# Quantised x and ctx as bytes inside fp16 words, with a row-sum correction matmul

## The diff under test

ScalarE writes each quantised value of x and ctx as an unsigned byte into the low half of a 16-bit word whose high half was set to 0x64 once, so that the word read as fp16 is 1024 + q. The second passes on VectorE and GpSimd are gone. ScalarE scales all of x, a tile of 2048 columns at a time, and its copy of the transposed x takes 1152 off instead of 128. The offset of ctx (1024 plus its zero point) leaves in fp32 accumulation: 16 matmuls give the row sums of quantised x, ScalarE and VectorE split them into a high and a low fp16 part, and one matmul per chunk and tile takes offset times row sum off. GpSimd sets the 0x64 halves with two memsets at the start. The block for a zero point off the middle is left with the terms of x's zero point. On VectorE 11, 4, 8, 9 and 5 selection steps stand between the start and the adds of the last chunk. ScalarE makes the leaves of unit 5 and the high part of unit 3 at earlier places.

```diff
+TOP = 1024.0
+TOP_WORD = float(np.array([0x64006400], np.int32).view(np.float32)[0])
+QUAD = 32
 BIT0_AFTER = (1, 5, 9)
-CENTRES_AFTER = {(2, 1): ((1, 2), (1, 3)), (2, 2): ((2, 0), (2, 1)), (2, 4): ((2, 2),), (2, 5): ((2, 3),),
-                 (3, 2): ((3, 0), (3, 1)), (3, 4): ((3, 3),)}
 POOL_ROWS = (6, 7)
-ACT_SCALES = (0, 2, 4)
 PAIRS = ((0, 1), (2, 3))
-POOL_CENTRES = [piece for pieces in CENTRES_AFTER.values() for piece in pieces]
...
-        q2_int = area[:, 32 * 256:].bitcast(I16).rearrange("p (s k n) -> p s k n", s=2, k=KT)
+        q2_bytes = area[:, 32 * 256:].bitcast(U8).rearrange("p (s k n b) -> p s k n b", s=2, k=KT, b=2)
...
-        rowq_int = area[:, 48 * 256:].bitcast(I16).rearrange("p (s n) -> p s n", s=HALVES)
+        rowq_bytes = area[:, 48 * 256:].bitcast(U8).rearrange("p (t n b) -> p t n b", t=NT, b=2)
...
-        c1k = sb("c1k", [P, 2, P], F16)
-        c2m = sb("c2m", [P, 2, NC], F16)
+        cz = sb("cz", [P, NC], F16)
+        r_hl = sb("r_hl", [P, NC], F16)
...
+            for s in (1, 0):
+                pool.memset(area[:, (32 + 16 * s) * 256:(48 + 16 * s) * 256].bitcast(F32), TOP_WORD).then_inc(tops_set, 1)
...
-                for a, i in enumerate(pool_leaves(n)):
+                for i in pool_leaves(n):
                     leaf_made(n, i)
-                    for c, j in CENTRES_AFTER.get((n, a), ()):
-                        ctx_centre(c, j)
-            def ctx_centre(c, j):
-                pool.wait_ge(ctx_scaled, PIECES * c + j + 1)
-                G.tensor_scalar(q2_piece(q2, c, j), q2_bytes(c, j), 1.0, -MID, ALU.mult, ALU.add).then_inc(q2_ready[1][j], 1)
-            def scale(n):
-                t, h = n // 2, n % 2
-                G.tensor_scalar(rowq_int[:, n], xs[:, t, h * UI:(h + 1) * UI], lq[:, 0, t:t + 1], lq[:, 1, t:t + 1],
-                                ALU.mult, ALU.add).then_inc(row_scaled[1], 1)
...
-                for m, c in ((c1m, C1), (c2m, C2)):
-                    width = m.shape[2]
-                    G.tensor_scalar(m[:, 0], ones[:, 0:width], der[:, c:c + 1], None, ALU.mult).then_inc(cm_hi, 1)
+                G.tensor_scalar(c1m[:, 0], ones[:, 0:P], der[:, C1:C1 + 1], 0.0, ALU.mult, ALU.add).then_inc(cm_hi, 1)
+                G.tensor_scalar(cz[:, :], ones[:, :], der[:, CZ:CZ + 1], 0.0, ALU.mult, ALU.add).then_inc(cm_hi, 1)
                 pool.wait_ge(cm_hi, 2)
-                for m, c in ((c1m, C1), (c2m, C2)):
-                    G.tensor_scalar(m[:, 1], m[:, 0], -1.0, der[:, c:c + 1], ALU.mult, ALU.add).then_inc(cm_hi, 1)
-                pool.wait_ge(cm_hi, 4)
-                G.tensor_scalar(c1k[:, :, :], c1m[:, :, :], float(KT), None, ALU.mult).then_inc(cm_ready, 1)
+                G.tensor_scalar(c1m[:, 1], c1m[:, 0], -1.0, der[:, C1:C1 + 1], ALU.mult, ALU.add).then_inc(cm_ready, 1)
             pool.wait_ge(lut_ready, 1)
             leaves(0)
-            pool.wait_ge(ln_ready, 1)
-            scale(1)
-            scale(3)
             zero_points()
-            pool.wait_ge(ln_ready, 2)
-            scale(5)
-            scale(6)
-            scale(7)
             leaves(1)
...
-            def scale(n):
-                t, h = n // 2, n % 2
-                A.activation(rowq_int[:, n], xs[:, t, h * UI:(h + 1) * UI], ACT.Identity, bias=lq[:, 1, t:t + 1],
-                             scale=lq[:, 0, t:t + 1]).then_inc(row_scaled[0], 1)
+            def scale(t):
+                act.wait_ge(tops_set, 1)
+                act.wait_ge(ln_ready, t // 2 + 1)
+                A.activation(rowq_bytes[:, t, :, 0], xs[:, t], ACT.Relu, bias=lq[:, 1, t:t + 1],
+                             scale=lq[:, 0, t:t + 1]).then_inc(row_scaled, 1)
             def q1_copy(n):
                 t, h = n // 2, n % 2
                 act.wait_ge(q1_full, n + 1)
                 A.activation(q1T[:, t, 8 * h:8 * h + 8].rearrange("p k m -> p (k m)"), acc_half[:, n % BANKS], ACT.Copy,
-                             bias=-MID).then_inc(q1_out, 1)
+                             bias=-(MID + TOP)).then_inc(q1_out, 1)
+            def r_high():
+                act.wait_ge(r_full, 1)
+                A.activation(r_hl[:, :], tp[:, 0], ACT.Identity, bias=der[:, KC1:KC1 + 1]).then_inc(r_hi, 1)
...
-                quantized = q2_bytes(c, j) if (c, j) in POOL_CENTRES else q2_piece(q2_int, c, j)
-                A.activation(quantized, ctx_piece(j), ACT.Relu, bias=par[:, Z2:Z2 + 1], scale=der[:, RS2:RS2 + 1]).then_inc(ctx_scaled, 1)
+                act.wait_ge(tops_set, 2)
+                A.activation(q2_bytes[:, c % 2, j * KP:(j + 1) * KP, :, 0], ctx_st[:, j], ACT.Relu, bias=par[:, Z2:Z2 + 1],
+                             scale=der[:, RS2:RS2 + 1]).then_inc(ctx_scaled, 1)
...
             leaves(0)
             root(1, slice(0, 2))
-            act.wait_ge(ln_ready, 1)
             scale(0)
-            scale(2)
+            scale(1)
             q1_copy(0)
             q1_copy(1)
             root(2, slice(2, 4))
             ctx_scale(0, 0)
-            act.wait_ge(ln_ready, 2)
-            scale(4)
+            scale(2)
+            scale(3)
             for n in range(2, HALVES):
                 q1_copy(n)
             ctx_scale(0, 1)
             leaves(1)
             ctx_scale(0, 2)
+            r_high()
             ctx_scale(0, 3)
...
             leaves(4)
+            w_high(3)
             x1_square(CH - 1, PAIRS[0])
             root(3, slice(0, 2))
             n_rows(0)
             n_rows(1)
+            leaves(5)
             w_copy(2)
-            w_high(3)
             x1_square(CH - 1, PAIRS[1])
             n_high(0)
             root(4, slice(2, 4))
             n_rows(2)
-            leaves(5)
             n_high(1)
...
+            step(V.tensor_scalar(col(CZ), par[:, Z2:Z2 + 1], TOP, -1.0 / QUAD, ALU.add, ALU.mult))
             a = step(V.tensor_tensor(col(SS), par[:, S1:S1 + 1], par[:, S2:S2 + 1], ALU.mult))
             after(a)
-            step(V.tensor_tensor(col(CC1), col(C1), col(C1), ALU.mult))
-            a = step(V.tensor_tensor(col(CC2), col(C2), col(C2), ALU.mult))
-            after(a)
-            a = step(V.tensor_tensor(col(CC1), col(CC1), col(CC2), ALU.add))
+            step(V.tensor_scalar(col(KC1), col(C1), float(D), None, ALU.mult))
+            a = step(V.tensor_tensor(col(CC1), col(C1), col(C1), ALU.mult))
...
-            def q1_clip(n):
-                by = n not in ACT_SCALES
-                dve.wait_ge(row_scaled[by], sum((m not in ACT_SCALES) == by for m in range(n + 1)))
-                V.tensor_scalar(rowq[:, n], rowq_int[:, n], 0.0, 255.0, ALU.max, ALU.min).then_inc(row_clipped, 1)
-            def ctx_centre(c, j):
-                dve.wait_ge(ctx_scaled, PIECES * c + j + 1)
-                V.tensor_scalar(q2_piece(q2, c, j), q2_piece(q2_int, c, j), 255.0, -MID, ALU.min, ALU.add).then_inc(q2_ready[0][j], 1)
+            def r_low():
+                dve.wait_ge(cm_hi, 2)
+                for q in (QUAD, 3 * QUAD):
+                    rows = slice(q, q + QUAD)
+                    V.tensor_scalar(cz[rows, :], cz[rows, :], -1.0, der[rows, CZ:CZ + 1], ALU.mult, ALU.add).then_inc(cz_lo, 1)
+                dve.wait_ge(r_hi, 1)
+                low = slice(2 * QUAD, P)
+                V.scalar_tensor_tensor(r_hl[low, :], tp[low, 0], der[low, KC1:KC1 + 1], r_hl[low, :], ALU.add, ALU.subtract).then_inc(r_lo, 1)
...
             x_stats(2)
-            for n in range(4):
-                q1_clip(n)
             x_stats(3)
             normal_q1(2, slice(2, 4))
-            some(1)
-            q1_clip(4)
-            q1_clip(5)
-            ctx_centre(0, 0)
-            q1_clip(6)
-            some(1)
-            q1_clip(7)
-            some(5)
-            ctx_centre(0, 1)
-            some(1)
-            ctx_centre(0, 2)
-            some(1)
-            ctx_centre(0, 3)
-            some(3)
-            ctx_centre(1, 0)
-            for t in range(NT):
-                x1_add(0, t)
-            ctx_centre(1, 1)
-            some(2)
+            some(11)
+            r_low()
+            some(4)
+            x1_chunk(0)
             dve.wait_ge(bias_in, 16)
             step(V.tensor_scalar(ro[:, 1], bia[:, :], col(TF), None, ALU.mult))
-            some(1)
-            some(4)
+            some(8)
             x1_chunk(1)
-            some(8)
-            ctx_centre(3, 2)
-            some(1)
+            some(9)
             x1_chunk(2)
-            some(4)
+            some(5)
             for n, pair in enumerate(PAIRS):
...
-                pe.wait_ge(row_clipped, n + 1)
+                pe.wait_ge(row_scaled, n // 2 + 1)
...
+            def row_sums():
+                for k in range(KT):
+                    last = T.matmul(tp[:, 0], ones[:, 0:P], q1T[:, :, k], start=k == 0, stop=k == KT - 1)
+                last.then_inc(r_full, 1)
             def off_middle(s, tiles):
                 for t in tiles:
                     for e in range(2):
                         for k in range(KT):
```

(28 more changed lines are left out.)

## The computation

```python
def fake_quant(x, scale, zp):
    q = jnp.clip(jnp.round(x / scale + zp), 0.0, 255.0)
    return (q - zp) * scale
...
# dequant_kbit: bit planes give an index, the index picks from a table per output row
x = x + jnp.tanh(g_xattn[0]) * jnp.matmul(fake_quant(_layernorm(x), s1, z1), fake_quant(ctx_4096, s2, z2))
x = x + jnp.tanh(g_ffn[0]) * (_layernorm(x) @ dequant_kbit(qweight, lut, bit).T + bias)
```

## The kernel as it stood

| | us |
|---|---|
| three timed runs | 262.37, 262.42, 263.59 |
| profiled execution, span of its slowest core (core 2) | 263.2 |
| profiled execution, spans of the eight cores | 255.7 to 263.2 |
| busy in that span: VectorE | 232.5 (88%) |
| busy: TensorE (matmul) | 194.2 (74%) |
| busy: GpSimd | 192.1 (73%) |
| busy: ScalarE | 171.8 (65%) |

### One profiled run, no edit

How to read it: one execution, slowest core, us unless ns; L and a number is a source line. 1 busy time by engine, 2 the same in 40 slices (tenths; PEclk the granted TensorE clock), 3 DMA queues, 4 the chain that set the end, 5 groups by cost and what they waited for, 6 DMA issues and landing times.

```text
span 263.2 us, 3075 instructions; the slowest of 8 cores (255.7 to 263.2 us)
## 1 busy us (share of the span) xinstructions
PE 194.2 (74%) x1056; PEld 102.7 (39%) x1056; DVE 232.5 (88%) x328; ACT 171.8 (65%) x189; POOL 192.1 (73%) x145
## 2 busy tenths in 40 slices
PE   0004279599499599944769992997995699988694
PEld 0004234245144344533654642553551345543351
DVE  4689699669989969899999999999999999999951
ACT  2315989679959953387896569578644774929430
POOL 2769689859958987047737568999919999899700
PEclk9999658979979979985598997799999689999799
DMA  4999959999980100000000001010100101001111
GB/s 94 306 321 313 294 198 242 310 318 335 301 261 0 42 5 2 4 0 0 0 2 0 2 0 40 0 44 0 41 2 0 40 0 40 2 0 40 40 42 40
DMA packets 13510, 24.50 MB, mean 93 GB/s; under 512 B 2736, under 2 KB 3760, under 8 KB 12976
## 3 DMA queue, kind: packets, MB, share of 16 engines
q1 hardware_dynamic: 13488, 24.19, 29.8%
HBM read 22.09 MB, written 2.10 MB: 92 GB/s over the span
## 4 chain that ended last, share of the span: by engine, by line
DVE 42%; PE 28%; issue 15%; POOL 6%; DMA 4%; ACT 3%; SPq 1%; DVEq 0%; ACTq 0%
DVE leaf L661 24%; PE acc L898 21%; DMA xs<-x 4%; DVE b L627 3%; DVE mk L640 3%; POOL leaf L309 3%; DVE area L754 3%; DVE st L691 3%; POOL w_hl L302 2%; PE acc L916 1%; POOL area L326 1%; PE acc L918 1%; PE acc L917 1%; PE tp L843 1%; ACT unread L433 1%
## 5 line engine op out<-in xcount | busy, mean ns | idle before, releaser
L661 DVE COPY_PREDICATED leaf<-mk,leaf 128x1024 f32<-128x1024 uint8 (+1 forms) x119 | 142.7, 1241 | 2.2 <-issue 0.3
L309 POOL TENSOR_SCALAR leaf<-b,lutd,lut 128x1024 f32<-128x1024 uint8 x91 | 117.7, 1302 | 30.9 <-DVE leaf L661 23.9
L898 PE MATMUL acc<-area,q_area 128*128 128x512 f16 x256 | 63.6, 414 | 10.4 <-issue 9.2
L399 ACT ACTIVATE leaf<-b,lut,lutd 128x1024 f32<-128x1024 uint8 x37 | 43.6, 1235 | 12.5 <-DVE leaf L661 7.8
L302 POOL TENSOR_TENSOR w_hl<-leaf,w_hl 128x1024 f16<-128x1024 f32 (+1 forms) x17 | 33.7, 1983 | 16.3 <-ACT w_hl L450 16.3
L898 PEld LDWEIGHTS acc<-area,q_area 128*128 128x128 f16 x256 | 26.5, 105 | 46.1 <-issue 20.1
L424 ACT ACTIVATE area<-area,par,der 128x2048 uint8<-128x2048 f32 (+1 forms) x16 | 32.8, 2086 | 5.2 <-PE acc L898 3.0
L450 ACT ACTIVATE w_hl<-leaf 128x1024 f16<-128x1024 f32 (+1 forms) x18 | 17.1, 958 | 22.6 <-DVE leaf L661 22.6
L843 PE MATMUL tp<-ident,w_hl 128*128 128x128 f16 x256 | 20.1, 239 | 15.5 <-POOL w_hl L302 15.5
L828 PE MATMUL acc<-ident,area 128*128 128x128 f16 x64 | 7.2, 303 | 28.2 <-DVE area L718 28.2
L916 PE MATMUL acc<-area 128*128 128x512 f16 x64 | 26.0, 406 | 1.1 <-ACT area L441 0.7
(11 more groups left out here) (88 smaller groups left out, 227.0 us busy)
## 6 DMA issues: line engine op xcount, KB each, us to landing
area<-ctx SPq DMA_DIRECT2D x16, 1024.0 KB, 11.0
xs<-x SPq DMA_DIRECT2D x4, 1024.0 KB, 12.5
out<-q_area SPq DMA_DIRECT2D x8, 256.0 KB, 2.0
qw<-planes SPq DMA_DIRECT2D x4, 256.0 KB, 3.4
lut<-lut SPq DMA_DIRECT2D x1, 64.0 KB, 4.0
par<-par SPq DMA_DIRECT2D x1, 3.0 KB, 3.0
bia<-bias SPq DMA_DIRECT2D x1, 4.0 KB, 15.4
```

The lines of the kernel that those rows point to most:

```text
L309: G.tensor_scalar(leaf[:, i], b0_bytes(n), lutd[:, n // 2, i:i + 1], lut[:, n // 2, 2 * i:2 * i + 1], ALU.mult, ALU.add).then_inc(pool_lea ...
L399: A.activation(first_leaf(n) if i == 0 else leaf[:, i], b0_bytes(n), ACT.Identity, bias=lut[:, n // 2, 2 * i:2 * i + 1], scale=lutd[:, n / ...
L661: V.copy_predicated(L[dst][:, part], mk_bytes[:, bit - 1, part], L[src][:, part]).then_inc(selected, 1)
L898: last = T.matmul(acc[:, t], q1T[:, t, k], q2[:, c % 2, k], start=k == 0, stop=k == KT - 1)
```

## On the chip

Run time went up by 1.6%.

The changed kernel takes 267.82 us (median; 267.60 to 268.55) against 263.00 us for the kernel before, timed on the same chip. The ratio is 1.0164, with an interval of 1.0117 to 1.0212: slower by 1.6%, about 4.3 us by the ratio and 4.8 us by the medians. Forecast were 257.5 us and a range that ended at 265.

The account below looks back on a forecast made before the run. The prediction took TensorE to set the pace between 36.5 and 112 us and VectorE behind it. Terms of -5.0 us (VectorE) and -0.2 us (TensorE) gave -5.2 us; it forecast 257.5 us, range 253.5 to 265.

Parts of the forecast that it names:

- ScalarE's wait for the row sums stays hidden behind TensorE: ScalarE waits before scaling the rest of chunk 0 and chunk 1, holding back ctx loads; expected hidden, no size given.
- Four selections ahead of the last adds save 5.0 us: VectorE: 37 selection steps instead of 33 ahead of the last chunk's adds, four at 1.24 us: -5.0 us.
- Most of the 11.6 us of second passes turns into waiting: VectorE loses eight clips (3.9 us) and seven centring passes (7.7 us), but mostly waits for TensorE instead.
- 32 matmuls cost 8.0 us of TensorE, the gaps give 9.2 back, so its stage ends where it did: TensorE, first product: +8.0 us for added matmuls, +1.0 for a later start, -9.2 for three gaps gone: -0.2 us.
- The start: TensorE starts later, as ScalarE scales all of x in four passes and copies q1 behind them: estimated +1 us.
- The strongest case for slower: TensorE's gaps stay, a jump costing the same at any length; stage ends 9 us later, kernel about 266 us.

## Afterwards

### Why the prediction was wrong

The main cause of the slowdown is one instruction of ScalarE in a bad place. It reads the row sums in program order ahead of the last ctx piece of chunk 0, and TensorE makes the sums only behind half of chunk 0. ScalarE stood idle for 7.5 us, from 43.5 to 51.1 us. With only that instruction moved behind three ctx passes and the high part of unit 0 (the first of the two fp16 parts of its weights), the kernel took 261.2 us, 0.9875 of the kernel before (0.9818 to 0.9931), where the changed kernel had 1.0164 (1.0117 to 1.0212). VectorE still stood 7.8 us on the sums in that run. With VectorE alone let past its wait, and ScalarE held, the kernel took 267.7 us on the same chip, ratio 1.0129. Moving the row-sum matmuls ahead of chunk 0 gave 0.988.

How 7.5 us on an engine that isn't the fullest reached the end is read in the trace of the changed kernel. The high part of unit 0 started at 53.6 us instead of 43.5, and GpSimd, which waits for it before it makes the leaves of unit 2, stood idle for 14.1 us. The loads of ctx wait for ScalarE to free the staging buffer, so the DMA rate fell from 235 to 133 GB/s between 36.5 and 52.5 us, and later pieces came late. The high part of unit 1, behind them in ScalarE's order, went from 71.1 to 79.9 us. These are GpSimd's timeline of the changed kernel, then ScalarE's of the changed kernel and of the kernel before:

```profile
54.75 2.14 POOL L296 TENSOR_TENSOR w_hl<-leaf,w_hl 128x1024 f16<-128x1024 f32 x1 [14.13 <-ACT w_hl L427]
```

```profile
79.93 1.04 ACT L427 ACTIVATE w_hl<-leaf 128x1024 f16<-128x1024 f32 x1
```

```profile
71.09 1.04 ACT L450 ACTIVATE w_hl<-leaf 128x1024 f16<-128x1024 f32 x1
```

This start divides all eight kernels, by the medians of the cores: it lies at 80.3 to 80.6 us in the three in which ScalarE stands on the sums for long, and at 72.4 to 74.1 us in the five in which it waits 1.5 us for them or not at all. The first three took 1.0096 to 1.0164 of the kernel before, the others 1 or less. ScalarE's leaf of unit 3 follows it, and VectorE waited 3.3 us for that, 1.8 us for GpSimd's next leaf, and 4.2 and 2.1 us again in unit 4. VectorE's timeline of the changed kernel shows it:

```profile
85.22 3.96 DVE L636 COPY_PREDICATED leaf<-mk,leaf 128x1024 f32<-128x1024 uint8 x3 [3.34 <-ACT leaf L370]
90.97 5.18 DVE L636 COPY_PREDICATED leaf<-mk,leaf 128x1024 f32<-128x1024 uint8 x4 [1.79 <-POOL leaf L303]
...
103.91 3.97 DVE L636 COPY_PREDICATED leaf<-mk,leaf 128x1024 f32<-128x1024 uint8 x3 [4.23 <-ACT leaf L370]
109.95 1.31 DVE L636 COPY_PREDICATED leaf<-mk,leaf 128x1024 f32<-128x1024 uint8 x1 [2.07 <-POOL leaf L303]
```

In the weight stage VectorE is busy 43.3 of 44.0 us, so what it waited before can't be made up there: the mask of the last unit started 4.2 us later (242.6 against 238.4 us, medians of the cores), and the kernel ended 4.3 to 4.8 us later. The links of this chain are read from the traces; what the experiments show by themselves is its start, ScalarE's place in line, and its end, the time. It is not the only path: with the schedule of before put back, VectorE waited only 2.1 us for leaves, and the kernel with the late sums was still slower than the one with the early sums (1.0096 against 0.997). There GpSimd, late behind ScalarE, made leaves beside the short operations of the second norm of the first two tiles, which took 4.9 us in place of 2.6.

Point by point:

- **"ScalarE's wait for the row sums stays hidden behind TensorE": wrong, and this step turned the sign.** It was seen, and weighed against the wrong engine. TensorE did not wait for it; the selections did, through GpSimd, the loads and ScalarE's own leaves. Both runs without that wait land 2.8% below the changed kernel (0.988 and 0.9875 against 1.0164). With this step right, the rest of the sum would have given the right side: 261.2 us was measured with the wait gone (0.988 of the kernel before, on a chip on which that took 265.3), where the forecast of 257.5 us was 0.981 of it.
- **"Four selections ahead of the last adds save 5.0 us": right in direction as far as shown, half the size.** With the sums early, this schedule against that of before gave 0.988 against 0.997, about 2.4 us, with intervals that just overlap. By the traces the rest went into waits for leaves. On the cores of the profiles, VectorE waited 9.1 us for TensorE at the adds with the new schedule and 16.4 us with that of before, but 9.2 us for leaves in place of 2.1. In unit 4, ahead of the last adds, it waited 1.60 us for a leaf that ScalarE makes only behind its squares of chunk 2, and 0.53 and 2.05 us for leaves of GpSimd. The short operations of the second norm do not explain it. Those of the first two tiles took 6.3 us with the new schedule and 2.6 with that of before, but those of the last two took 2.3 and 6.7, so both together took 8.6 and 9.3 us (medians of the cores).
- **"Most of the 11.6 us of second passes turns into waiting": right.** VectorE's busy time fell by 10.0 us (232.5 to 222.5), and even with ScalarE's wait gone the kernel gained about 3.2 us, the new schedule included. With the sums early and the schedule of before, which leaves mainly the second passes as a gain, the ratio was 0.997 (0.9925 to 1.0015), not shown to differ from 1.
- **"32 matmuls cost 8.0 us of TensorE, the gaps give 9.2 back, so its stage ends where it did": right about the end, partly by luck, and it mattered less than thought.** The matmuls took 0.216 us each, 6.9 us in all. Two of the three gaps went and one of 2.65 us stayed, 6.6 us back. The start was 2.0 us later (38.49 against 36.53), not 1. That is +2.3 us where -0.2 was forecast. Yet on the core of the profile TensorE ended chunk 2 at 94.4 us, where VectorE's wait for the last tile of it had ended at 97.1 before; the medians of the eight cores are 94.7 and 94.8. On that core the granted clock was 1.00, 1.00 and 0.91 in the three stretches from 36.5 to 91.7 us, and 0.82, 0.93 and 0.91 before, which no term of the sum had. TensorE also did not set the pace to the end of its stage: on all eight cores of the changed kernel it stood 2.5 us on VectorE's adds behind chunk 2. And with the whole offset path left out the kernel took 261.2 us all the same (ratio 0.9853), and TensorE stood 6.1 us on those adds. (The terms add up to -5.2 us, so 257.2 and not 257.5 us; nothing hangs on it.)
- **The strongest case for slower named the wrong mechanism.** Its 266 us lay near the measured 267.8 by luck: it came from gaps that stay, and 6.6 of their 9.2 us went.

### What to carry to other kernels

When an engine is given a new wait, list what stands behind it in that engine's own order, and follow each item to its reader, not only to the engine that bounds the stage: a late copy here held a second engine, the loads, and the leaves for which a third then waited. Such an instruction goes behind all that is ready before its data, or its data is made earlier; both left every engine its work here and were worth 2.8%. A cost that shows up in one place is to be counted in all of them: the short operations of the second norm got 3.7 us dearer for the first two tiles with the new schedule, and 4.4 us cheaper for the last two. And a marker such as "the adds of the last chunk come 9 us earlier" says nothing while work moved past it: measure at a point with the same work ahead of it in both kernels.

### What the runs showed of the hardware

- **Short VectorE operations beside GpSimd.** In the second norm of the first two tiles, VectorE's operations on 128x2 elements take 0.16 us while GpSimd is idle and about 1.1 us while it makes leaves of 1.2 us each, where they read two tensors. These are VectorE's and GpSimd's timelines of the changed kernel:

```profile
114.44 1.12 DVE L717 TENSOR_TENSOR shift<-mv,shift 128x2 f32<-128x2 f32 x1
115.60 1.15 DVE L718 TENSOR_TENSOR shift<-shift 128x2 f32<-128x2 f32 x1
116.78 1.15 DVE L719 TENSOR_TENSOR mv<-mv,shift 128x2 f32<-128x2 f32 x1
```

```profile
112.01 5.91 POOL L303 TENSOR_SCALAR leaf<-b,lutd,lut 128x1024 f32<-128x1024 uint8 x5
```

  In the run with the row sums early and the schedule of before, GpSimd had nothing to do from 104.5 us on, and the second of these operations took this:

```profile
95.43 9.02 POOL L303 TENSOR_SCALAR leaf<-b,lutd,lut 128x1024 f32<-128x1024 uint8 x7
```

```profile
104.71 0.16 DVE L718 TENSOR_TENSOR shift<-shift 128x2 f32<-128x2 f32 x1
```

  The Trainium skill, page "SBUF — State Buffer", section "SBUF: two separate sides", says that a VectorE operation with two SBUF inputs and a GpSimd operation that reads SBUF contend for a shared pair of ports, which the one that starts first holds for its whole instruction while the other waits. The trace agrees: each of the short operations takes about as long as one leaf. The three in a row delay this norm, of the first two tiles, by some 3 us. In the kernel before it was the norm of the last two tiles that ran beside GpSimd's leaves: its fourteen short operations took 5.7 us there and 2.3 us in the changed kernel, and those of the first two tiles 2.3 and 6.3 us (medians of the cores). No run here took GpSimd's leaves away alone.
- **Gaps of TensorE at a jump.** Ahead of the last piece of a chunk TensorE jumped over 272 matmuls and stood 2.85, 3.45 and 2.94 us, with nothing recorded that it waited for; over 136 it did not stand. With 128 to jump over, two of the three gaps are gone, and one of 2.65 us is left in chunk 1, one matmul behind the jump (2.40 to 2.99 us on the eight cores). In the run without the offset path, which jumps over the same 128, there was none on any core. What causes the one that stayed is open.
